# A block of the shared expert counted as early instead of late: LATE from 8 to 6

**Profile.** One profiled execution on the slowest core, in us unless ns is written; L12 is line 12 of the kernel. 1 busy time (PEld: TensorE's weight loads), 2 busy tenths in 40 slices (PEclk: granted clock), 3 DMA queues, 4 the chain that ended last, 5 costly groups with the idle time before them and its releaser, 6 DMA issues. The chain is left out here.

```text
span 276.7 us, 6124 instructions
## 1 busy us (share of the span) xinstructions
PE 233.9 (85%) x1891; PEld 181.0 (65%) x1891; DVE 179.9 (65%) x512; ACT 172.8 (62%) x415; POOL 145.8 (53%) x150
## 2 busy tenths in 40 slices
PE   0584788979789999999997599999999999999900
PEld 0263464666466476676765599999999999775800
DVE  3599998799888885569874056666666666644200
ACT  2753988986987984543342686877767686633300
POOL 1000000017777777778871027777777777775950
PEclk9999887989999999999999799999999999999985
DMA  6999400002323323222953942655455533211992
GB/s 209 398 352 358 173 0 0 2 1 100 114 102 108 114 98 113 106 103 76 301 208 93 290 139 90 169 172 169 135 165 155 169 102 107 77 47 50 96 177 31
DMA packets 24863, 37.83 MB, mean 137 GB/s; under 512 B 3681, under 2 KB 16865, under 8 KB 24273
## 3 DMA queue, kind: packets, MB, share of 16 engines
q1 hardware_dynamic: 15264, 22.03, 26.3%
q0 software_dynamic: 9568, 15.41, 19.9%
HBM read 22.03 MB, written 19.73 MB: 151 GB/s over the span
## 5 line engine op out<-in xcount | busy, mean ns | idle before, releaser
L1045 POOL DMA_INDIRECT table<-rows,place x64 | 65.5, 1023 | 61.9 <-DVE place L808 42.8
L1086 POOL DMA_INDIRECT out<-w_full x51 | 49.3, 966 | 33.1 <-DVE w_full L1022 19.1
L1015 DVE SCALAR_TENSOR_TENSOR hid<-bank,h_scale,n1T 128x512 f32<-128x512 f32 (+1 forms) x39 | 27.4, 703 | 29.9 <-ACT n1T L657 27.7
L440 PE MATMUL bank<-xT_hi,w_split 128*128 128x256 f16 (+1 forms) x156 | 41.0, 265 | 0.8 <-issue 0.3
L442 PE MATMUL bank<-xT_hi,w_split 128*128 128x256 f16 (+1 forms) x156 | 40.9, 264 | 0.0
L441 PE MATMUL bank<-xT_lo,w_split 128*128 128x256 f16 (+1 forms) x156 | 40.7, 263 | 0.0
L452 PE MATMUL bank<-w_full,hid 128*128 x284 | 38.7, 277 | 0.1
L587 ACT ACTIVATE n1T<-bank,g_scale 128x512 f32<-128x512 f32 x32 | 21.8, 687 | 23.3 <-PE bank L394 23.1
L452 PEld LDWEIGHTS bank<-w_full,hid 128*128 128x128 f32 x284 | 34.8, 192 | 1.3 <-issue 0.2
L406 PEld LDWEIGHTS bank<-w_full,hid 128*128 128x128 f32 x256 | 31.9, 198 | 1.8
L406 PE MATMUL bank<-w_full,hid 128*128 128x128 f32 x256 | 32.3, 282 | 0.0
(11 more groups left out here) (142 smaller groups left out, 434.7 us busy)
## 6 DMA issues: line engine op xcount, KB each, us to landing
w_full<-table SPq DMA_DIRECT2D x24, 264.0 KB, 3.0
rows<-in_x SPq DMA_DIRECT2D x8, 512.0 KB, 7.7
w_full<-in_weights SPq DMA_DIRECT2D x3, 1152.0 KB, 11.5
table<-in_pads SPq DMA_DIRECT2D x1, 2112.0 KB, 8.7
table<-in_pads SPq DMA_DIRECT2D x8, 264.0 KB
x_ring<-table SPq DMA_DIRECT2D x8, 264.0 KB, 3.4
out<-rows POOLq DMA_DIRECT2D x8, 256.0 KB, 7.6
table<-rows,place POOLq DMA_INDIRECT x64, 2.4
```

What stands on the lines that cost most here:

```text
L440: mm(o, w_of(kind, e, 0, c), xT_hi[k][:, 0:w], start=True, stop=False)
L1015: v.scalar_tensor_tensor(out=hid[j % 4][:, 0:w], in0=up_bank[j % 2][:, 0:w], scalar=h_scale[:, 0:1], in1=silu[j % 2][:, 0:w], op0=ALU.mult ...
L1045: g.indirect_dma_start(table[:, :], bass.IndirectOffsetOnAxis(ap=place[:, i:i + 1], axis=0), rows[:, i, :], None).then_inc(done, 16)
L1086: g.indirect_dma_start(out[:, :], bass.IndirectOffsetOnAxis(ap=x_in[k][:, s, 2 * D:2 * D + 1].bitcast(I32), axis=0), x_in[k][:, s, 0:D], N ...
```

**Old kernel.**

| What | Value |
| --- | --- |
| Time, median of 3 (lowest to highest) | 280.41 us (278.89 to 281.13) |
| The profiled execution: its own time, its span | 278.91 us, 276.7 us |
| TensorE busy | 233.9 us (85%) |
| VectorE busy | 179.9 us (65%) |
| ScalarE busy | 172.8 us (62%) |
| GpSimd busy | 145.8 us (53%) |
| Scatters into the table (L1045) | 64, mean 1023 ns |
| Scatters to the output (L1086) | 71, 51 of them from `w_full` with mean 966 ns |
| Accumulating DMAs (L1093) | 8 of 256 KB, median 7.6 us to landing |

**Task.**

```python
def _L0_ffn_ref(hidden_states, gate_w, shared_gate, shared_up, shared_down, r_gate, r_up, r_down):
    ...
    shared_out = _swiglu(x, shared_gate, shared_up, shared_down)
    logits = x @ gate_w.T
    top_id = jnp.argmax(logits, axis=-1)
    score = jax.nn.sigmoid(jnp.max(logits, axis=-1))
    xs = x * score[:, None]
    def body(acc, ws):
        wg, wu, wd, e = ws
        xe = jnp.where((top_id == e)[:, None], xs, 0.0)
        return (acc + _swiglu(xe, wg, wu, wd), None)
    ...
    return (shared_out + routed_out).reshape(b, s, h)
x = L0_attn_x
x = x + _L0_attn_ref(_layernorm(x, axis=-1), L0_attn_A, L0_attn_B, L0_attn_C, L0_attn_D)
x = x + _L0_ffn_ref(_layernorm(x, axis=-1), ...)
```

**Patch.** One constant goes from 8 to 6. EARLY becomes 10, FIRST becomes 15, and `block_of(b)` begins with block 6 in place of block 8. Blocks 6 and 7 become early ones: their rows are scattered after `base`, behind the first 24 sub-tiles, where 32 stood ahead of `base` until now. Fifteen shared blocks stand ahead of the routed tiles, one behind them, and six accumulating DMAs are left.

```diff
 ROUTE = 5
-LATE = 8
+LATE = 6
 MIDDLE = 5
```

**Estimate beforehand.** The prediction took GpSimd's queue of scatters, not TensorE, to bound the kernel around the change. A 9.0 us later routed stage less 3.3 us for two accumulating DMAs gave 5.7 us slower: 286.0 us, range 282.5 to 289.0.

**Effect.** Run time went up by 1.5%.

The changed kernel took 284.47 us (median of 10 executions, 281.68 to 285.89), the kernel before 280.37 us beside it. The ratio is 1.0153, with a 95% interval from 1.0117 to 1.0189. By the ratio the change made the kernel 4.3 us slower; the medians differ by 4.1 us. The profiled execution after has a span of 282.8 us, against 276.7 us.

A forecast was written before the change was run, and what follows sets the result against it.

The forecast's parts named there:

- GpSimd's queue of scatters bounds this stage: Around the change: 64 table scatters, one each 1.27 us, set the pace; TensorE idles 3.97 us before the first tile.
- The gap of 9.3 us, and the last scatter 9.0 us later: GpSimd after the 24th scatter: idle about 9.3 us until the first `base`, so the last scatter ends about 9.0 us later.
- TensorE's idle time stays, and the routed stage moves back whole by 9.0 us: Ahead of the tiles: two added shared blocks, about 8.8 us, leave TensorE's idle time; the routed stage comes 9.0 us later.
- Two adds fewer win 3.3 us at the end: Kernel's end: eight accumulating DMAs moved their data in about 13.3 us, so dropping two is worth 3.3 us.
- The adds start as soon as the last result is stored: Kernel's end: the adds wait for the last stored result, so taking two shared blocks from the end wins nothing.
- The other way round, 281.9 us if the scatters ended in time: Start of tiles: last scatter stays near 146, TensorE alone starts tiles 4.8 us later, 3.3 us back: 281.9 us.
- the first term: The routed stage's delay behind GpSimd's later last scatter: 9.0 us, carried whole into the sum.

**Why the prediction was right, and where it was off.**

The change made the kernel 4.3 us slower by the ratio (1.0153, 1.0117 to 1.0189; medians 280.37 and 284.47 us). The main cause: GpSimd sends the 64 table scatters one each 1.27 us, and with six late blocks it has only 24 of them in hand until VectorE has added the first shared part (the first `base`), so that it idles for 9.58 us, and all routed tiles wait for its last scatter. A single wait that makes this gap, added to the kernel before with nothing else changed, made that kernel 7.8 us slower (ratio 1.0279, 1.0249 to 1.0308).

- **GpSimd's queue of scatters bounds this stage: right.** With the late blocks reduced to six and thirteen shared blocks kept ahead of the tiles, TensorE stood idle for 11.17 us, and the time was 1.0194 times that of before (1.0156 to 1.0232). With fifteen blocks ahead, no gap and six adds, the latter by leaving two out, it was 0.9977 times (0.9958 to 0.9995). The slowdown goes with the gap. Fifteen blocks ahead cost something too: with no gap and all eight accumulating DMAs (adds) the kernel was 3.3 us slower (ratio 1.0119, 1.0079 to 1.0158); that is what two adds fewer win back.
- **The gap of 9.3 us, and the last scatter 9.0 us later: right.** The gap measured 9.58 us. Counted from the first `base`, the last scatter starts 8.75 us later.
- **TensorE's idle time stays, and the routed stage moves back whole by 9.0 us: this step failed.** The idle time fell from 3.97 to 2.45 us, and the first routed result came 7.45 us later, not 9.0. The prediction took the end of the last scatter for the only thing that starts the loads from the table. In the kernel before, the first load stands 3.54 us behind the end of that scatter (146.17 to 149.71); after, 2.02 us (155.90 to 157.92). The added wait, which delays the scatters of the kernel before and leaves all else, gave 2.01 us as well; the three kernels with six late blocks show 2.01 to 2.02 us, and the three whose last scatter starts at 145 to 146 us show 3.45 to 3.76 us. So before the change something else ended later than the scatters. The candidate is the map of the tiles on VectorE, which ends at 147.14, 2.57 us ahead of that load (lines below); the load also waits for it and reads its row number from it. That it is the map is argued from these times, as no run moved the map alone. In the changed kernel the later scatters hide 1.5 us of this.
- **Two adds fewer win 3.3 us at the end: right in size.** From the first add to the end the time fell from 20.74 to 17.34 us, by 3.40 us, and leaving out two adds of eight in a kernel without the gap took off 3.38 us.
- **The adds start as soon as the last result is stored: off by 1.07 us.** The pause ahead of the first add is 3.02 us after and 1.95 us before. It isn't the number of adds, since the kernel with eight late blocks and two adds left out also paused 1.95 us. All three kernels with six late blocks show 3.02 us, though the shared part of the first late block had long been ready in each. The profile of the changed kernel names ScalarE's last shared block, ready at 264.97, as what ended the pause at 265.46, but the first add doesn't need that block; and with thirteen blocks ahead the pause was the same, with no shared part finished near its end (the next began at 265.42, the first add at 265.33). What makes it stays open.
- **The other way round, 281.9 us if the scatters ended in time: too high.** With fifteen blocks ahead, no gap and two adds left out the kernel took 278.58 us, against 279.45 us for the kernel before beside it. The sum had TensorE start the tiles 4.8 us later, with 3.3 us back from the adds. The routed transposes did come 4.6 us later with fifteen blocks ahead and no gap, but the first result only 3.2 us later. Most of the 1.4 us between lies in the next shared block, which TensorE, with no idle time ahead of the tiles, ran in 1.95 us in place of 3.13 us.

The measured terms are +8.75 (up to the last scatter) - 1.30 (from there to the first result) + 1.07 (the pause) - 3.40 (the adds) = +5.1 us in the two traces; the forecast had +9.0 - 3.3 = +5.7 us. What is off is the first term, which reached the routed stage as 7.45 us. That the two sums lie only 0.6 us apart is in part luck: the pause of 1.07 us, which the forecast did not have, made up for most of the 1.55 us that it had too much here.

The lines of the kernel before on which the third point rests, the end of the map on VectorE and the first load from the table:

```profile
146.96 0.18 DVE L975 TENSOR_SCALAR tile_weights<-tile_expert_f 128x39 int32<-128x39 f32 x1
149.71 6.58 SPq L279 DMA_DIRECT2D w_full<-table  x8
```

**What to carry to other kernels.**

When an engine works through a queue without a gap, ask how much of it can start before the first dependent item, and until when that lasts: here 32 scatters of 1.27 us ran from 61.3 to 102.0 us, just until the first shared part was added at 101.1 us, and 24 ended at 91.8 us. A constant that seems to trade work at the end for work in the middle can also set this cover. And before a delay is carried on whole to the next stage, look for a second wait that ends near the first; it takes its share off the delay.

**What the runs showed of the hardware.**

**TensorE's clock behind an idle time.** With no idle time ahead of the tiles, the shared block behind the first transposes took 1.95 us; behind 2.45 to 11.57 us of idle time (four kernels) it took 3.13 to 3.62 us, and behind 1.33 us, in the kernel with the rows of two blocks sent ahead, again 1.95 us. The windows of the kernel with the added wait, and then of the one with fifteen blocks ahead and eight adds (stretch, its length, busy time of TensorE, weight loads, VectorE, ScalarE and GpSimd, granted clock, DMA share, GB/s):

```profile
155.00:160.00 5.00, 0.00 (x0) 0.00 (x0) 0.00 (x0) 0.00 (x0) 0.97 (x1) 0.70 0.26 78
160.00:165.00 5.00, 1.47 (x7) 1.48 (x8) 0.00 (x0) 2.81 (x9) 0.00 (x0) 0.50 0.92 292
```

```profile
155.00:160.00 5.00, 5.00 (x36) 3.67 (x36) 1.85 (x3) 3.02 (x7) 0.00 (x0) 1.00 0.88 266
160.00:165.00 5.00, 4.50 (x42) 4.04 (x41) 0.85 (x2) 4.83 (x15) 0.00 (x0) 1.00 0.63 226
```

The granted clock fell to 0.50, the lower of its two levels (1.2 GHz), while TensorE stood idle, and the first work behind it still ran at that level; with no idle time it stayed at 1.00 (2.4 GHz). The Trainium skill, "TensorE: Matmul & The Clock Gate", Part 1, states that a gate sets the array's clock to one of these two levels by how busy it has been; these rows agree.

**Two scatters that took longer than the rest.** In all seven kernels two scatters take 2.10 to 2.90 us in place of the usual 0.97 us, each beside a VectorE instruction that splits the routed weights. The timeline of the changed kernel, VectorE and GpSimd:

```profile
126.14 2.34 DVE L855 SCALAR_TENSOR_TENSOR w_split<-w_full,w_mul,w_split 128x2048 f16<-128x2048 f32 x1
...
126.59 2.72 POOL L1045 DMA_INDIRECT table<-rows,place  x1 [0.30 <-issue]
```

The scatter starts 0.45 us behind the VectorE instruction and ends 0.83 us behind its end, as if its work had only begun then. The Trainium skill, "SBUF — State Buffer", section "Who interferes with whom", states that a VectorE instruction with two inputs in SBUF contends with a GpSimd instruction that reads SBUF. L855 has two such inputs, the scatter takes its places from SBUF (`place`), and this row agrees. The two slow scatters together take 4.99 us before and 4.82 us after, so they are no part of the slowdown.
